# First layer norm of a graph kernel: the last quarter's mean and variance on GpSimd, the middle quarters' statistics on VectorE in pieces of eight tiles

**Trace summary.** How to read it: one execution, slowest core, us unless ns; L and a number is a source line. 1 busy time by engine, 2 the same in 40 slices (tenths; PEclk the granted TensorE clock), 3 DMA queues, 4 the chain that set the end, 5 groups by cost and what they waited for, 6 DMA issues and landing times.

```text
span 442.9 us, 7799 instructions
## 1 busy us (share of the span) xinstructions
PE 422.6 (95%) x2472; PEld 368.1 (83%) x2472; DVE 375.8 (85%) x994; ACT 312.5 (71%) x587; POOL 110.7 (25%) x209
## 2 busy tenths in 40 slices
PE   7679999979999999999999999999999999999995
PEld 6467888869888888888788888999999988887884
DVE  5999999998688888887678888878878789888995
ACT  3779999964777777777767766867767765575552
POOL 4578532313779676630000000000000000000000
PEclk9999999999999999999999999999999999999999
DMA  8920000000000000000000000000000000002116
GB/s 243 332 70 1 1 3 0 0 0 1 2 0 1 1 0 0 0 0 2 0 1 1 0 1 0 1 2 0 1 1 0 2 1 0 1 24 72 48 47 191
DMA packets 14213, 11.68 MB, mean 26 GB/s; under 512 B 1123, under 2 KB 12390, under 8 KB 13926
## 3 DMA queue, kind: packets, MB, share of 16 engines
q1 hardware_dynamic: 12118, 10.11, 7.6%
q10 hardware_dynamic: 2064, 1.18, 1.0%
HBM read 7.10 MB, written 4.19 MB: 25 GB/s over the span
## 4 chain that ended last, share of the span: by engine, by line
PE 78%; DVE 15%; issue 2%; ACT 2%; DMA 1%; DVEq 1%; ACTq 0%
PE ps L1052 48%; PE ps L1196 12%; PE ps L1200 6%; DVE score L768 4%; DVE score L734 3%; PE ps L1032 3%; DVE stats L683 2%; PE ps L1098 2%; DVE xs L782 1%; PE ps L1007 1%; PE ps L1044 1%; ACT work L643 1%; DVE stats L724 1%; PE ps L1143 1%; PE ps L1122 1%
## 5 line engine op out<-in xcount | busy, mean ns | idle before, releaser
L643 ACT ACTIVATE work<-ps,bl 128x512 f32<-128x512 f32 (+2 forms) x204 | 111.1, 628 | 26.7 <-PE ps L1200 19.3
L1052 PE MATMUL ps<-h_hi,wl_hi 128*128 128x512 f32 (+3 forms) x252 | 93.5, 371 | 0.9 <-DVE xs L924 0.8
L1052 PE MATMUL ps<-h_hi,wl_lo 128*128 128x512 f32 (+3 forms) x252 | 92.8, 368 | 0.0
L1052 PE MATMUL ps<-h_lo,wl_hi 128*128 128x512 f32 (+3 forms) x252 | 92.7, 368 | 0.0
L633 ACT ACTIVATE work<-work 128x512 f32<-128x512 f32 (+2 forms) x56 | 31.5, 571 | 45.4 <-DVE work L919 34.6
L496 POOL TENSOR_SCALAR v_norm<-xs,scale,shift 128x128 f32<-128x128 f32 x64 | 44.0, 701 | 42.8 <-DVE s_lo L844 36.4
L1052 PEld LDWEIGHTS ps<-h_hi,wl_hi 128*128 128x128 f32 x252 | 47.5, 188 | 8.3 <-issue 1.2
L1052 PEld LDWEIGHTS ps<-h_lo,wl_hi 128*128 128x128 f32 x252 | 47.4, 188 | 6.6
L1052 PEld LDWEIGHTS ps<-h_hi,wl_lo 128*128 128x128 f32 x252 | 47.5, 188 | 5.6
L1196 PE MATMUL ps<-s_hi,wl_hi 128*128 128x512 f32 (+2 forms) x144 | 51.7, 362 | 0.0
L1196 PE MATMUL ps<-s_hi,wl_lo 128*128 128x512 f32 (+2 forms) x144 | 51.2, 358 | 0.0
(11 more groups left out here) (137 smaller groups left out, 940.1 us busy)
## 6 DMA issues: line engine op xcount, KB each, us to landing
result<-xs SPq DMA_DIRECT2D x12, 256.0 KB, 2.3
work<-in_w_ih_t SPq DMA_DIRECT2D x1, 1024.0 KB, 10.5
work<-in_w_hh_t SPq DMA_DIRECT2D x1, 1024.0 KB, 9.5
xs<-in_x SPq DMA_DIRECT2D x2, 256.0 KB, 3.6
xs<-in_x SPq DMA_DIRECT2D x1, 512.0 KB, 5.8
result<-xs SPq DMA_DIRECT2D x4, 128.0 KB, 2.5
result<-xs ACTq DMA_DIRECT2D x4, 128.0 KB, 2.8
adj_raw<-in_adj ACTq DMA_DIRECT2D x1, 256.0 KB, 6.8
```

Source lines behind the costliest of these rows:

```text
L643: nc.scalar.activation(lw[:, par, g, 0:cols], ps[:, 4 * par + g, 0:cols], ACT.Tanh if g == G else ACT.Sigmoid, bias=bl[:, (p - 1) * GATES ...
L1052: ins = nc.tensor.matmul(dst, a, b, start=start and n_ == 0, stop=stop and n_ == 2)
```

**Old kernel.**

| | before |
|---|---|
| median of 3 runs | 445.54 us |
| span of the profiled execution | 442.9 us |
| PE busy | 422.6 us (95%) |
| DVE (VectorE) busy | 375.8 us (85%) |
| ACT (ScalarE) busy | 312.5 us (71%) |
| POOL (GpSimd) busy | 110.7 us (25%) |

**Reference program.**

```python
h = jnp.maximum(_layernorm(x, axis=-1), 0.0)
x = x + _L0_gnn_ref(h, adj, L0_gnn_W, L0_gnn_a)     # graph attention: masked softmax of s1_i + s2_j, times h W
h = jnp.maximum(_layernorm(x, axis=-1), 0.0)
x = x + _L1_gnn_ref(h, adj, ...)                    # two graph convolutions, then four LSTM passes over node windows

def _layernorm(x, axis=-1, eps=1e-05):
    m = jnp.mean(x, axis=axis, keepdims=True)
    v = jnp.var(x, axis=axis, keepdims=True)
    return (x - m) / jnp.sqrt(v + eps)
```

**Change tried.** The statistics of quarters 1 and 2 are taken in four pieces of eight tiles, one each at the end of the ticks 1 to 4, and GpSimd makes scale and shift for each piece. Quarter 3 (tiles 48 to 63) gets no bn_stats. GpSimd sums x and its square over the 128 features by halving: one addition of 16x64 elements a partition, then halves of it in place, down to one. The scratch for it lies in the upper half of `work`. These sums come behind the four pieces and ahead of GpSimd's preparations for stage B. ScalarE waits for the scale of every pair, in the loop too. `second_scale` waits for 16 statistics fewer, as 16 fewer are counted.

```diff
+    EIGHTS = [(QUARTER + 8 * k, 8) for k in range(4)]
...
+        squares = work[:, 4096:4096 + QUARTER * D].rearrange("p (k f) -> p k f", f=D)
+        fold = work[:, 4096 + QUARTER * D:4096 + QUARTER * D * 3 // 2].rearrange("p (k f) -> p k f", f=D // 2)
...
-            for c, (lo, cnt) in enumerate(X_GROUPS):
+            def sums(v, cnt, to):
+
+                w = D // 2
+                done(nc.gpsimd.tensor_tensor(fold[:, 0:cnt, 0:w], v[:, :, 0:w], v[:, :, w:D], ALU.add))
+                while w > 2:
+                    w //= 2
+                    done(nc.gpsimd.tensor_tensor(fold[:, 0:cnt, 0:w], fold[:, 0:cnt, 0:w], fold[:, 0:cnt, w:2 * w],
+                                                 ALU.add))
+                done(nc.gpsimd.tensor_tensor(to, fold[:, 0:cnt, 0], fold[:, 0:cnt, 1], ALU.add))
+
+            def last_quarter():
+
+                lo = TILES - QUARTER
+                xq = xs[:, lo:TILES, :]
+                a, b, c = (v[:, 0:QUARTER] for v in (ln_a, ln_b, ln_c))
+                pool.wait_ge(x_in[len(X_GROUPS) - 1], 16)
+                sums(xq, QUARTER, b)
+                done(nc.gpsimd.tensor_tensor(squares[:, :, :], xq, xq, ALU.mult))
+                sums(squares, QUARTER, a)
+                done(nc.gpsimd.tensor_scalar(c, b, -1.0 / D, 0.0, ALU.mult, ALU.add))
+                nc.gpsimd.tensor_scalar(a, a, 1.0 / D, EPS, ALU.mult, ALU.add)
+                done(nc.gpsimd.tensor_tensor(b, c, c, ALU.mult))
+                done(nc.gpsimd.tensor_tensor(a, a, b, ALU.subtract))
+                sc, sh = scale[:, 0, lo:TILES], shift[:, 0, lo:TILES]
+                done(nc.gpsimd.tensor_tensor(sc, a, half[:, 0:QUARTER], ALU.pow))
+                nc.gpsimd.tensor_tensor(sh, c, sc, ALU.mult).then_inc(ln_ok, QUARTER // 4)
+                pool.wait_ge(ln_ok, PAIRS)
+
+            for c, (lo, cnt) in enumerate(X_GROUPS[0:FIRST] + EIGHTS):
...
+            last_quarter()
...
-                pool.wait_ge(stats_ok, TILES + (c + 1) * QUARTER)
+                pool.wait_ge(stats_ok, TILES + c * QUARTER)
...
-                    if isinstance(t, int):
-                        act.wait_ge(ln_ok, t + 1 if t < 7 else PAIRS)
+                    act.wait_ge(ln_ok, t + 1)
...
-                if isinstance(t, int) and 1 <= t < 4:
-
-                    for part in range(2):
-                        first_statistics(FIRST + t - 1, part)
+                if isinstance(t, int) and 1 <= t < 5:
+
+                    first_statistics(FIRST + (t - 1) // 2, (t - 1) % 2)
```

**Predicted.** VectorE was taken to set the pace in stage A's ticks 1 to 3, all three engines being full from tick 5; 3.1 us fewer statistics less 0.3 us of ScalarE's wait gave 2.8 us, so 442.7 us, range 441.6 to 444.8.

**Effect.** New time over old: 1.0071, so slower.

The changed kernel takes 448.17 us (median of 6 runs, 447.87 to 450.29) against 445.25 us for the kernel before (444.63 to 447.07, 6 runs): the ratio is 1.0071, 95% interval 1.005 to 1.0092. It is slower by about 3 us. The profiled execution has a span of 446.0 us, against 442.9 us before.

A forecast was written before the change was run, and what follows sets the result against it.

The forecast's parts named there:

- VectorE gives up 3.1 us of statistics, 2.8 us of it at the end: Stage A: 3 x 3.10 us of VectorE statistics become 4 x 1.55, 3.1 us less; 2.8 us net at stage A's end.
- A tick can fall by 1.4 us at most: Stage A, ticks 1 to 3: ScalarE and TensorE need about 5.0 us themselves, so 6.4 us falls by at most 1.4.
- ScalarE's new wait in the loop costs 0.3 us: Stage A's loop: ScalarE's added wait for the scale costs perhaps 0.3 us in all.
- GpSimd's own schedule: Last quarter's sums, squares, power and small operations: some 22 us, about 36 to 58 us; second norm's scales end near 83 us.
- GpSimd's part should be hidden: GpSimd's last-quarter work adds no time: pair 12 needs its scale only near 70 us, the second norm begins later.
- the strongest way to the other side: GpSimd's folds at half speed beside VectorE, pair 12 or second norm 8 us late: near 448.5 us; slower overall 0.07.

**Why the prediction was wrong.**

The prediction was 442.7 us, 2.8 us faster; measured were 448.17 us, slower by 0.71% (0.5% to 0.92%), and outside of the range of 441.6 to 444.8.

- **The main cause.** In stage A two operations of VectorE, 128x4 elements each, that combine two tensors in SBUF (`low` and `ebias`, which make the bias of the exponentials), ended only when the GpSimd tensor_tensor (addition or squaring) that was running had ended: 1.60, 1.08, 1.00 and 2.17 us in place of 0.15. They stand on the chain that sets the end. With all of GpSimd's work kept and one operand of the two operations read from PSUM in place of SBUF (which leaves the row maximum out of the bias), the kernel took 441.75 us (0.9905 of the kernel before, 0.987 to 0.994). The same edit on the kernel before left it at 445.72 us (ratio 0.9998). With GpSimd's sums and squares left out and the two operations as they were, the kernel took 444.13 us (0.9964).
- **"VectorE gives up 3.1 us of statistics, 2.8 us of it at the end": about right.** By the start of VectorE's last passes over the scores, tick 5 came 3.45 us earlier, of which 0.29 us were there at tick 1 already, where the change had not acted yet. With the operand in PSUM tick 16 was 2.7 us earlier (89.94 us against 92.62) and so was the end of the profiled execution (440.2 against 442.9 us); by the medians it was 3.3 us (441.75 against 445.02).
- **"A tick can fall by 1.4 us at most": slightly wrong, and not in the sum.** The ticks 1 to 3 fell from 6.38 to 4.84 us, by 1.54. The cap would have given 3 x 1.4 - 1.55 = 2.65 us, and 2.35 us less the 0.3 us of ScalarE's wait; the 2.8 us are 3.1 less 0.3 and leave it out. As there was no such cap, that cost nothing.
- **"ScalarE's new wait in the loop costs 0.3 us": not seen.** With the operand in PSUM the eleven ticks took 54.92 us, against 55.15 us in the kernel before, which lacks the wait.
- **GpSimd's own schedule: right.** Its work on the last quarter took from 36.29 to 56.61 us, where 36 to 58 us were estimated; the scales of the second norm were ready at 83.3 us, and its normalisation still waited 5.9 us for TensorE.
- **"GpSimd's part should be hidden": this is the step that failed.** It looked only for GpSimd being late, and put the cost of its work to VectorE at nothing without a reason; measured were 5.25 us of stalls beside the sums. It took the rate from single additions and subtractions of 0.7 to 1.3 us in a trace in which these small operations were never held up by one. It put the strongest way to the other side the wrong way round too: GpSimd's folds slowed beside VectorE, with pair 12 late by 8 us and 448.5 us in the end. GpSimd was not slowed (512 elements took 1.27 us before and 1.28 us after, 1024 took 2.36 us); it was VectorE that waited. The time it gave is near the measured one by chance.
- **What the loss is made of.** From tick 5 to tick 16 it was 6.43 us. The four stalls make 5.25 us. Behind the first two TensorE had idled for 1.96 us and then ran at 0.55 of full speed; its product took 1.96 us in place of 1.02, and VectorE waited 0.57 us for it. (An execution with a mean granted clock of 1.000 was no faster, 447.98 us, so what the clock adds to the end is not shown.) The preparations for stage B, moved from 36.6 us to 56.7 us, added three visible stalls, where `low` or `ebias` lasted 0.54, 0.22 and 0.59 us, 0.9 us too long in all. That is 6.7 us, 0.3 us more than the loss: ticks without a stall took 4.97 us in the changed kernel, and a tick of the kernel before took 5.01 us on average.

The Trainium skill's page "SBUF — State Buffer", section "Who interferes with whom", states the rule that bears on this: two SBUF inputs on VectorE contend with a GpSimd instruction that reads SBUF, since the second input comes through a shared read interface. The trace and the run with the PSUM operand agree: `ebias` beside the second large addition took 2.17 us with two SBUF inputs and 0.16 us with one.

**What to carry to other kernels.**

Before work moves to an idle GpSimd, list what VectorE does on the critical chain at that time, and look for operations with two inputs in SBUF, however small: each can cost up to the length of one GpSimd instruction (here 0.15 became 2.17 us). What helps is to keep one operand in PSUM (the stalls were gone here, in a run that left out the row maximum to do so), or to keep GpSimd's instructions short: cut to 128 elements, the stalls beside the sums fell from 5.25 to 1.3 us, though the time only came back to that of the kernel before. Stalls beside work that the change merely moved count too. A small operation whose mean is far above its shortest, and that ends 0.02 us behind an instruction of another engine, is the sign of it in a trace; it is booked as busy time, not as a wait.

**What the runs showed of the hardware that was not expected.**

- The wait isn't tied to the length of a GpSimd instruction alone. The power of 16 elements reads two tensors in SBUF and lasts 2.92 us, and in the changed kernel `low` and `ebias` ran in the middle of it without delay. So they did in the kernel before (`low` at 35.54 us, 0.17 us, in a power of 33.21 to 36.12 us):

```profile
72.41 2.92 POOL L420 TENSOR_TENSOR scale<-ln_a,half 128x16 f32<-128x16 f32 x1
...
73.81 0.15 DVE L775 SCALAR_TENSOR_TENSOR low<-m,wh 128x4 f32<-128x4 f32 x1
...
74.22 0.15 DVE L779 SCALAR_TENSOR_TENSOR ebias<-m,low 128x4 f32<-128x4 f32 x1
```

  The Trainium skill's page "SBUF — State Buffer" says in its section "SBUF: two separate sides" that the shared ports are held for the whole instruction. For the additions and the squares the trace agrees to 0.02 us; for the power it doesn't, and there the measurement decides. An addition of 16 elements took 0.22 us, so some 2.7 us of the power are not the moving of its data; whether this is why it holds nobody up, no run tested. The earliest of these operations started 0.96 us behind the start of a power.
- GpSimd's copies, with one input in SBUF, hold `low` up as well: without the sums, `low` started at 42.24 us and ended at 42.55 us, beside a cast that ended at 42.53 us.
- Moving GpSimd's work by a few microseconds is not neutral, even where it is late for nobody. In the kernel before none of its instructions made `low` or `ebias` last longer than 0.21 us; without the sums, the same preparations, 4.7 us later, cost 0.8 us over eleven ticks.
- Whether TensorE's clock drops behind a gap was not decided by the length of the gap. Four of the six traces show a drop to the lower level behind or within a gap of 1.4 to 3.0 us: the changed kernel, the run without the sums, and the two runs with the PSUM operand. In the changed kernel and in the run without the sums a gap of 2.0 and 2.1 us was followed by two stretches of 2 us with 0.54 to 0.60 of full speed. The kernel before has three gaps of 2.1 to 3.0 us, and the clock stayed full behind each. One of them lasts from 25.02 to 28.00 us (stretch, its length, PE busy, granted clock):

```profile
26.00:28.00 2.00, 0.00 (x1) 1.00 0.00 0
28.00:30.00 2.00, 1.92 (x9) 1.00 0.00 0
```
